# Two-layer attention, recurrence and expert kernel: router chain, tail order, context sums on VectorE, and a Newton reciprocal root

## The edit

Seven pieces:

- The reciprocal root for the first sequence's norm is computed on VectorE, by a shift, a subtraction from a constant and three Newton steps, where ScalarE took a square root and VectorE refined its reciprocal. Its rows are normalised at place 30 of the plan, not 35.
- The second half of layer 0 is finished by VectorE from PSUM; ScalarE's copy of it is gone.
- The normalised rows are released to TensorE in four parts of four tiles; the router's logits of the second sequence start behind each part.
- The gate chain writes its choices as bf16 at once; one product and one subtraction become one operation. The places come from TensorE ready summed (`places1`, in place of `counts` for layer 1), and VectorE reads them in PSUM.
- The four products with `W_omega` go ahead of the counts on TensorE (order 1, 2, 3, 0), and VectorE evacuates them ahead of the choice of slots.
- The four parts of the context and their squares are added on VectorE, and TensorE takes one product a column block where it took four.
- In the tail, the weighting of the experts' rows and the first residual sums are put between other steps, and the last four tiles are finished and stored in two parts.

```diff
...
           16: [("combine", 0)], 19: [("combine", 1)], 21: [("gate", 0), ("gate", 1)], 25: [("finish", 0)], 26: [("finish", 1)],
-          28: [("norm", 0)], 33: [("root",)], 35: [("norm", 1)], 39: [("x_turn", 0)], 41: [("x_turn", 1)], 45: [("logits1",), ("scale",)]}
+          28: [("norm", 0)], 30: [("norm", 1)], 39: [("x_turn", 0)], 41: [("x_turn", 1)], 45: [("logits1",), ("scale",)]}
 MAX_TILES = ((3, 0, 2, 1), (7, 4, 6, 5))
...
                 sp.dma_start(yb[:, tiles, :], ys[1][T + c * S:T + (c + 1) * S, :].rearrange("(n p) d -> p n d", p=P)).then_inc(ld_y1[c], 16)
-            for c in range(4):
-                sp.wait_ge(Z["x2_done"], c + 1)
-                sp.dma_start(out_t[:, 4 * c:4 * c + 4, :], x1[:, 4 * c:4 * c + 4, :]).then_inc(Z["out_done"], 16)
-            sp.wait_ge(Z["out_done"], 64)
+            for i, (t0, t1) in enumerate(((0, 4), (4, 8), (8, 12), (12, 14), (14, 16))):
+                sp.wait_ge(Z["x2_done"], i + 1)
+                sp.dma_start(out_t[:, t0:t1, :], x1[:, t0:t1, :]).then_inc(Z["out_done"], 16)
+            sp.wait_ge(Z["out_done"], 16 * 5)
...
             def sqrt_of(times):
-                tiles = (slice(0, QT), slice(QT, NT), slice(0, NT))[times - 1]
+                tiles = (slice(QT, NT), slice(0, NT))[times - 1]
                 act.wait_ge(Z["sqrt_in"], times)
...
                         gate_half(0, step[1])
-                    elif step[0] == "root":
-                        sqrt_of(1)
                     elif step[0] == "scale":
...
                 act.copy(attnT[:, 512 * c:512 * c + 512], psM[:, c % 2, :]).then_inc(Z["aT_sb"], 1)
-            for c in range(2, 4):
-                act.wait_ge(Z["s_ps"], c - 1)
-                act.copy(s_sb[:, 4 * c:4 * c + 4, :], psM[:, c % 2, :].rearrange("p (n d) -> p n d", d=D)).then_inc(Z["s_done"], 1)
-            sqrt_of(2)
+            sqrt_of(1)
             for c in range(2, 4):
...
                     elif (e, k) == (6, 3):
-                        act.activation(cosT, ctxT[:, 2, :], ACT.Square).then_inc(Z["sq_done"], 1)
+                        act.activation(sinT, ctxT[:, 2, :], ACT.Square).then_inc(Z["sq_done"], 1)
                     elif (e, k) == (6, 5):
-                        act.activation(sinT, ctxT[:, 3, :], ACT.Square).then_inc(Z["sq_done"], 1)
+                        act.wait_ge(Z["sum_in"], 2)
+                        act.activation(tmpB, ctxT[:, 3, :], ACT.Square).then_inc(Z["sq_done"], 1)
                     elif (e, k) == (7, 1):
...
             act.copy(sums[:, 1, :], psO[:, 512:1024]).then_inc(Z["sum_sb"], 1)
-            sqrt_of(3)
+            sqrt_of(2)
...
                 tiles = slice(QT * b, QT * b + QT)
-                dve.tensor_scalar(rstd[:, 0, tiles], mv[:, tiles, 1], EPS, None, ALU.add).then_inc(Z["sqrt_in"], 1)
+                if b == 0:
+                    root_by_steps(tiles)
+                else:
+                    dve.tensor_scalar(rstd[:, 0, tiles], mv[:, tiles, 1], EPS, None, ALU.add).then_inc(Z["sqrt_in"], 1)
...
-                dve.wait_ge(Z["sqrt_out"], b + 1)
-                refine(slice(QT * b, QT * b + QT))
+                if b == 1:
+                    dve.wait_ge(Z["sqrt_out"], 1)
+                    refine(slice(QT, NT))
                 dve.wait_ge(Z["scattered"], 32 * NT)
...
                                             ALU.subtract, ALU.mult)
-                ins.then_inc(Z["xn1_ready"], 1)
+                    if n % 4 == 3:
+                        ins.then_inc(Z["xn1_ready"], 1)
...
+            def root_by_steps(tiles):
+                var, half, inv, t = (rstd[:, i, tiles] for i in range(4))
+                link(dve.tensor_scalar(var, mv[:, tiles, 1], EPS, None, ALU.add))
+                link(dve.tensor_scalar(half.bitcast(I32), var.bitcast(I32), 1, None, ALU.logical_shift_right))
+                link(dve.tensor_scalar(inv.bitcast(I32), half.bitcast(I32), -1.0, float(0x5F3759DF), ALU.mult, ALU.add))
+                for _ in range(3):
+                    link(dve.scalar_tensor_tensor(t, inv, -0.5, inv, ALU.mult, ALU.mult))
+                    link(dve.tensor_tensor(t, t, var, ALU.mult))
+                    link(dve.scalar_tensor_tensor(inv, t, 1.5, inv, ALU.add, ALU.mult))
...
             assert next(choice, None) is None and next(positions, None) is None
-            dve.wait_ge(Z["s_done"], 2)
             for c in range(2, 4):
-                link(finish(0, c))
+                tiles = slice(4 * c, 4 * c + 4)
+                dve.wait_ge(Z["gated"], 2)
+                dve.wait_ge(Z["s_ps"], c - 1)
+                link(dve.tensor_tensor(ya[:, tiles, :], ya[:, tiles, :], psM[:, c % 2, :].rearrange("p (n d) -> p n d", d=D), ALU.mult))
+                link(dve.tensor_tensor(x1[:, tiles, :], x1[:, tiles, :], ya[:, tiles, :], ALU.add))
             norm_moments(1)
...
             link(dve.tensor_tensor(R[0], R[1], over_experts(r_[1]), ALU.mult))
-            first_max(R[0], r_[0], R[2], R[4], r_[4])
-            link(dve.tensor_tensor(R[4], R[2], R[0], ALU.mult))
-            link(dve.tensor_tensor(R[1], R[0], R[4], ALU.subtract))
-            first_max(R[1], r_[1], R[3], R[4], r_[4])
-            dve.tensor_copy(sel_b[:, 0, :, :], R[2])
-            dve.tensor_copy(sel_b[:, 1, :, :], R[3]).then_inc(Z["selb_ready"], 1)
+            chosen = [sel_b[:, 0, :, :], sel_b[:, 1, :, :]]
+            first_max(R[0], r_[0], chosen[0], R[4], r_[4])
+            link(dve.scalar_tensor_tensor(R[1], chosen[0], 0.0, R[0], ALU.is_equal, ALU.mult))
+            first_max(R[1], r_[1], chosen[1], R[4], r_[4])
+            dve.sem_inc(Z["selb_ready"], 1)
+            link(dve.scalar_tensor_tensor(R[3], chosen[0], 0.0, chosen[1], ALU.is_equal, ALU.mult))
             dve.wait_ge(Z["pre_ps"], 2)
-            pre = [R[5], R[6]]
-            tot = [R[7], R[8]]
-            dve.tensor_copy(rt[:, 5:9, :, :], psM[:, 1, :].rearrange("p (a n e) -> p a n e", a=4, e=E)).then_inc(Z["pre_sb"], 1)
-            dve.wait_ge(Z["pre_sb"], 2)
-            def pair(a):
-                return a.rearrange("p (g i) e -> p g i e", i=2)
-            for a in range(2):
-                ins = dve.tensor_tensor(pair(pre[a])[:, :, 1, :], pair(pre[a])[:, :, 1, :], pair(tot[a])[:, :, 0, :], ALU.add)
-            link(dve.tensor_tensor(pair(R[9])[:, :, 0, :], pair(tot[0])[:, :, 0, :], pair(tot[0])[:, :, 1, :], ALU.add))
-            link(dve.tensor_scalar(pair(R[9])[:, :, 0, :], pair(R[9])[:, :, 0, :], float(C1), None, ALU.min))
-            link(dve.tensor_tensor(pair(pre[1]), pair(pre[1]),
-                                   pair(R[9])[:, :, 0, :].unsqueeze(2).to_broadcast([P, G1, 2, E]), ALU.add))
-            dve.scalar_tensor_tensor(R[4], pre[0], 1.0, R[2], ALU.add, ALU.mult)
-            link(dve.scalar_tensor_tensor(R[10], pre[1], 1.0, R[3], ALU.add, ALU.mult))
-            link(dve.scalar_tensor_tensor(R[10], R[2], 0.0, R[10], ALU.is_equal, ALU.mult))
+            pre = [psM[:, 1, 128 * a:128 * a + 128].rearrange("p (n e) -> p n e", e=E) for a in range(2)]
+            total = psM[:, 1, 256:384].rearrange("p (n e) -> p n e", e=E)
+            link(dve.tensor_scalar(R[7], total, float(C1), None, ALU.min))
+            dve.scalar_tensor_tensor(R[4], pre[0], 1.0, chosen[0], ALU.add, ALU.mult)
+            link(dve.tensor_tensor(R[6], pre[1], R[7], ALU.add))
+            link(dve.scalar_tensor_tensor(R[10], R[6], 1.0, R[3], ALU.add, ALU.mult))
             link(dve.tensor_tensor(R[4], R[4], R[10], ALU.add))
...
                                   R[4][:, n:n + 2, :].unsqueeze(3).to_broadcast([P, 2, E, C1]), ALU.is_equal).then_inc(Z["oh_ready"], 1)
+                if n == 0:
+                    dve.tensor_copy(R[5], pre[0]).then_inc(Z["pre_sb"], 1)
...
+            dve.wait_ge(Z["om_ps"], 4)
+            for c in range(4):
+                dve.scalar_tensor_tensor(tmpA[:, 512 * c:512 * c + 512], psE[:, c // 2, 512 * (c % 2):512 * (c % 2) + 512], vecs[:, 0:1],
+                                         pscale[:, 512 * (c % 2):512 * (c % 2) + 512], ALU.add,
+                                         ALU.mult).then_inc(Z["om_done"], 1)
...
             slots = C[:, C_SLOT:C_SLOT + NT * E].rearrange("p (n e) -> p n e", e=E)
+            dve.wait_ge(Z["pre_sb"], 2)
             for a in range(2):
-                picked(r_[2 + a], R[2 + a], pre[a], R[4])
-                link(dve.tensor_tensor(R[10], pre[a], slots, ALU.add))
-                picked(r_[6 + a], R[2 + a], R[10], R[4])
+                picked(r_[2 + a], chosen[a], R[5 + a], R[4])
+                link(dve.tensor_tensor(R[10], R[5 + a], slots, ALU.add))
+                picked(r_[6 + a], chosen[a], R[10], R[4])
                 link(dve.tensor_scalar(r_[5], r_[2 + a], float(C1), None, ALU.is_lt))
...
-            for c in range(4):
-                dve.wait_ge(Z["om_ps"], c + 1)
-                dve.scalar_tensor_tensor(tmpA[:, 512 * c:512 * c + 512], psE[:, c // 2, 512 * (c % 2):512 * (c % 2) + 512], vecs[:, 0:1],
```

(103 more changed lines are left out.)

## What the kernel has to compute

```python
# x: (2, 1024, 128) f32
xn = layernorm(x)
s = causal_attention(xn, WQ, WK, WV, WO)             # 16 heads of 8
g = silu(moe_top2(xn, gate, w1, w2, w3))             # 8 experts, inner 512
x = x + s * g
xn = layernorm(x)
# layer 1, branch s: a recurrence over the sequence
phi = cumsum((xn @ W_omega.T + b_omega) * exp(log_scale) / sqrt(t), axis=1)
re, im = xn * cos(phi), xn * sin(phi)
mr, mi = cumsum(re) / t, cumsum(im) / t
ctx = concat([re, im, mr*cos(phi) + mi*sin(phi), mi*cos(phi) - mr*sin(phi)])   # 512 wide
s = gelu(layernorm(ctx) * gamma_beta @ W1.T + b1) @ W2.T + b2
# layer 1, branch g: 8 groups of 256 tokens, 8 experts, capacity 64 a group
raw = softmax(xn @ router)
m1, m2 = one_hot(first max), one_hot(second max)     # of the 8 experts
p1 = cumsum(m1) - m1                                 # place in the expert's slots
p2 = cumsum(m2) - m2 + min(sum(m1), capacity)        # as m1 is cut at the capacity
g = silu(dispatch to slots, gelu(X @ w0) * (X @ w1) @ wo, combine by the gates)
x = x + s * g
```

## Where the time went without the edit

| what | value |
|---|---|
| time, median of 3 runs | 677.25 us (674.18 to 678.84) |
| the profiled execution's own time | 678.03 us |
| its span | 676.2 us |
| mean granted clock of TensorE | 0.946 |
| busy TensorE / VectorE / ScalarE / GpSimd | 89% / 71% / 49% / 23% |
| chain that ended last, by engine | TensorE 69%, VectorE 21%, ScalarE 4%, issue 4% |

### Its profile

The page is one execution under the profiler, slowest core; times in us unless marked ns, Lnnn a source line. Parts: engine busy times, 40 slices in busy tenths (PEclk is TensorE's granted clock), DMA queues, the critical chain, the costliest instruction groups (busy, mean ns, idle before and its releaser), DMA issues.

```text
span 676.2 us, 12466 instructions
## 1 busy us (share of the span) xinstructions
PE 604.2 (89%) x4259; PEld 370.3 (55%) x4260; DVE 477.6 (71%) x1160; ACT 329.6 (49%) x586; POOL 156.7 (23%) x146
## 2 busy tenths in 40 slices
PE   2888999999999998999999987836899979999995
PEld 1524644435454446999999534333446636656553
DVE  7799889999988986555555883047888667832438
ACT  1742466666757666555555586530323612352232
POOL 2000000000234330333333100000078868322200
PEclk9868899999999999999999997966989989999999
DMA  8980606060731531111110520160012143210312
GB/s 183 246 279 3 226 2 197 2 197 22 193 85 45 150 104 34 48 48 47 49 49 25 141 60 1 34 218 0 1 42 64 21 122 101 87 37 17 102 39 63
DMA packets 53676, 57.20 MB, mean 85 GB/s; under 512 B 8634, under 2 KB 37338, under 8 KB 53578
## 3 DMA queue, kind: packets, MB, share of 16 engines
q1 hardware_dynamic: 49294, 49.73, 26.2%
q0 software_dynamic: 4320, 6.81, 3.1%
q10 hardware_dynamic: 12, 0.01, 0.0%
HBM read 42.19 MB, written 18.85 MB: 90 GB/s over the span
## 4 chain that ended last, share of the span: by engine, by line
PE 69%; DVE 21%; ACT 4%; issue 4%; DMA 1%; SPq 0%; ACTq 0%; DVEq 0%; PEldq 0%
PE banks L1480 10%; PE banks L1601 9%; PE banks L1542 7%; PE banks L1726 6%; PE banks L1559 6%; PE banks L1492 5%; PE banks L1715 5%; PE banks L1712 4%; DVE banks L1071 3%; PE banks L1771 3%; DVE mpart L1074 3%; ACT arena L692 2%; PE banks L1545 2%; DVE mpart L1069 1%; PE banks L1424 1%
## 5 line engine op out<-in xcount | busy, mean ns | idle before, releaser
L692 ACT ACTIVATE arena<-banks 128x512 f32<-128x512 f32 (+1 forms) x304 | 156.3, 585 | 103.2 <-PE banks L1545 59.0
L1542 PE MATMUL banks<-arena 128*128 128x512 bf16 (+3 forms) x384 | 118.2, 335 | 9.6 <-ACT arena L692 6.0
L1559 PE MATMUL banks<-arena 96*128 96x512 bf16 (+3 forms) x384 | 121.3, 347 | 4.6 <-DVE mpart L1071 2.5
L1074 DVE TENSOR_REDUCE mpart<-banks 128x1 f32<-128x512 f32 x128 | 85.9, 685 | 9.3 <-PE banks L1559 8.7
L1071 DVE CUSTOM_DVE_ANT_0 banks<-banks,arena 128x512 f32<-128x512 f32 (+1 forms) x128 | 78.9, 637 | 9.1 <-PE banks L1559 6.7
L1480 PE MATMUL banks<-arena 128*128 128x128 f32 x624 | 76.3, 275 | 1.0 <-ACT arena L642 1.0
L1480 PEld LDWEIGHTS banks<-arena 128*128 128x128 f32 x624 | 72.8, 192 | 1.5 <-ACT arena L642 1.5
L1601 PE MATMUL banks<-arena 128*9 128x512 f32 (+3 forms) x768 | 72.9, 499 | 0.0
L739 ACT ACTIVATE arena<-banks 125x512 f32<-125x512 f32 (+2 forms) x48 | 28.6, 596 | 84.3 <-PE banks L1712 72.8
L1542 PEld LDWEIGHTS banks<-arena 128*128 128x128 bf16 x384 | 38.3, 101 | 57.1 <-issue 26.1
L543 POOL DMA_INDIRECT slots<-rows_a,posn x16 | 15.5, 967 | 193.9 <-PE banks L1542 184.8
(11 more groups left out here) (268 smaller groups left out, 900.2 us busy)
## 6 DMA issues: line engine op xcount, KB each, us to landing
k_parts<-arena SPq DMA_DIRECT2D x6, 768.0 KB, 7.9
arena<-in_L_ffn_experts_w_dram SPq DMA_DIRECT2D x2, 2048.0 KB, 10.9
arena<-results SPq DMA_DIRECT2D x8, 512.0 KB, 7.0
arena<-k_parts SPq DMA_DIRECT2D x7, 576.0 KB
arena<-q_parts SPq DMA_DIRECT2D x28, 144.0 KB
arena<-in_L_ffn_w_kernel_dram SPq DMA_DIRECT2D x8, 344.0 KB, 3.3
slots<-in_pad_rows_dram SPq DMA_DIRECT2D x1, 2535.0 KB, 10.9
arena<-slots SPq DMA_DIRECT2D x39, 65.0 KB, 1.8
```

The lines of the kernel that those rows point to most:

```text
L692: act.activation(Pr[:, r % 4, heads[0]:heads[-1] + 1, 0:n], ring_e[e % 3][:, 0:len(heads) * n].rearrange("p (j c) -> p j c", j=len(heads)) ...
L1074: ins = dve.tensor_reduce(part, ps[:, 0:n], AX_X, ALU.max)
L1542: ins = pe.matmul(ring_e[e % 3][:, at * n:at * n + n], QK[:, slot, j, 1, P * kt:P * kt + P], QK[:, slot, j, 0, q:q + n], start=True, stop= ...
L1559: ins = pe.matmul(ps[:, at * n:at * n + n], QK[0:TALL, slot, j, 0, P * i:P * i + P], QK[0:TALL, slot, j, 1, 512 * half:512 * half + n], st ...
```

## On the chip

Faster: a run takes 2.8% less time than it did.

The changed kernel takes 658.49 us (median of 4 runs, 656.93 to 659.01) where the kernel before takes 678.02 us (4 runs, 674.18 to 678.84): a ratio of 0.9719, 95% interval 0.9677 to 0.9761, so 19.5 us or 2.8% faster. The forecast was 660 us, 654 to 667; it was worked out from 677.25 us, the median of the kernel before at that time.

A forecast was written before the change was run, and what follows sets the result against it. Nothing was taken to bound the kernel as a whole; each stretch has its own last engine. Terms 3.5 + 8.3 + 3 + 2.8 = 17.6, cut to 17.2 us for a lower dispatch clock, gave 660 us, range 654 to 667.

The forecast's parts named there:

- The root on VectorE: First sequence's norm: ScalarE's two table loads go and TensorE's 3.93 us idle behind them; Newton steps fit on VectorE; 3.5 us.
- The router: Second layer's router: dispatch starts near 464.2 instead of 472.53, through four shorter waits or chains; 8.3 us.
- the residual sum from PSUM: Router's start: VectorE takes the second half's attention output from PSUM without waiting for two ScalarE copies; about 1.6 us.
- halves of transposes and logits: Router: transposes and logits in halves overlap the norm and the copies; 1.8 us.
- the shorter chain: Router's gate chain: loses a copy of 0.69 us and about seven small operations; 2 us in all.
- having the W_omega products out of the way: Router: four products of 6.11 us between counts and dispatch run during the gate chain, ending about when it does.
- kept back 0.4 us: Held back from the 17.6 us sum for a lower clock at the dispatch, leaving 17.2 us.
- The experts and the slot scatters: Behind the router: VectorE's work behind the one-hots keeps its length, so both move by the same 8.3 us.
- The sums on VectorE: Context's sums: moment blocks of 3.57 us fall to a quarter, 5.3 us off TensorE, 2.3 given back; net 3.
- The tail: Kernel's end: weighted rows move into earlier gaps, the last tiles go in halves; 2.8 us.
- the gelu: Tail: named with TensorE's last layer as what sets the end once VectorE's late work is moved.

The follow-up runs named there:

- router's front: Changed kernel with ScalarE copying the second half's attention output again, and TensorE waiting for all eight normalised tiles and both copies before the logits; 661.33 us.

## Review

### Why the prediction was right, and which term was mis-sized

**Main cause.** No single piece makes the 19.5 us; shorter waits between engines and less work on TensorE, in four places, add up to it, and the router is the largest. The profile puts 7.8 us into the router, from layer 0's end to VectorE's taking of the first expert product, 6.9 us into the last part of layer 0's attention, 2.6 us into the experts, and 3.0 us into the tail with its store; 0.9 us of spread ahead of all changed code goes against them. The pieces undone one at a time cost 4.9 us (root back on ScalarE), 4.3 (old tail), 2.8 (router's front), 2.4 (order of the products with W_omega) and 2.0 (sums back on TensorE), 16.4 us together. Counted by each variant's ratio to the kernel before they are 3.9, 4.5, 1.9, 2.6 and 2.4 us, each uncertain by about 4 us, so the shares rest on the stretches of the profiles. VectorE's shorter choice chain was not undone; in the trace the stretch from reading the logits to the first one-hot fell from 10.12 to 7.89 us.

**The root on VectorE: right in kind, half the size.** The prediction saw ScalarE's two table loads and TensorE's 3.93 us of idle time behind them, and counted 3.5 us. The last part of layer 0's attention became 6.9 us shorter, and grew by 6.7 us when the root was put back on ScalarE at its old place. The step that missed was taking the idle time as the whole price. Behind it TensorE ran the next 7 us at a granted clock of 0.55, mostly its lower level of 1.2 GHz; sixteen products took 3.18 us there and 1.69 us in the changed kernel, where the clock stayed at 1.00. ScalarE's exponentials then waited for TensorE in turn (3.05 us at 415.40). The Trainium skill, page "TensorE: Matmul & The Clock Gate", part 1 on the clock gate, says that an array which has stood idle goes back to 1.2 GHz; the trace agrees here, with 0.55 behind 3.93 us, but at the tail of the kernel before the clock was still 1.00 behind 3.05 us. On VectorE itself the Newton steps are not faster: the rows of the norm begin 8.52 us behind the first residual sum, where they began 7.59 us behind it. What they save is ScalarE's time, and TensorE's behind it.

**How the 6.7 us divide.** A square root of eight spare columns on ScalarE, with its result unused and the Newton steps kept, cost 3.05 us in the stretch: two loads of 1.28 us, an idle time of 3.02 us, and a granted clock of 0.53 over 3.5 us, then 0.98. There the low clock added nothing to the idle time in the end: the changed kernel's TensorE waits 1.01 us a little later for VectorE's rows (at 410.71), and with the spare root this wait is gone. The other 3.7 us belong to ScalarE having to take part in the norm: a wait of 0.92 us for VectorE between the two loads, an idle time of 3.93 us, and a clock of 0.50 and then 0.62 over 7 us. The later place of the norm's rows, which was undone along with the root, shows no part in it, as VectorE began them 0.03 us behind the root's last operation. The Trainium skill, page "ScalarE: Activation LUTs", section "What ACT_TABLE_LOAD costs", gives about 1283 ns for the load and about 1380 ns more for a drain with each change of set. The first figure is the 1.28 us of the rows; here the first load began 0.02 us after the last exponential ended and the next operation followed 0.01 us behind the load, so no drain of that length shows in this run.

**The router: right for the dispatch, a little long for what follows.** Forecast 8.3 us sooner for the dispatch and all behind it; it was 8.8 us at the dispatch, 9.3 at TensorE's first expert product, 7.8 where VectorE takes that product, and 6.9 at the slot scatters. The parts came close: 1.4 us for the residual sum from PSUM (forecast 1.6), 2.0 for halves of transposes and logits (1.8), 2.2 for the shorter chain (2), and the remaining 3.1 (2.9) from having the W_omega products out of the way. What fell off behind is the lower clock at the dispatch, for which the prediction kept back 0.4 us: the dispatch ran at a clock of 0.65 in its first 4.2 us and took 15.70 us, not 13.98. That is not a fixed price. In the variant with only the tail's old order, so with the same instructions up to there, it took 14.00 us at a clock of 1.00. When the W_omega products were put back behind the counts, the dispatch started 4.34 us later and took 13.98 us, and the whole lost only 2.4 us.

**The experts and the slot scatters were to move by the router's 8.3 us: near for their starts, not for what came of it.** The scatters started 12.9 us earlier on the span (492.13 and 479.22) and ended 9.8 us earlier (546.32 and 536.51), and the loads for expert 4 wait for them. The 3.1 us between are two pauses of GpSimd, at 520.43 and 524.13, of 0.91 and 2.75 us where 0.30 is the rule. TensorE waited 4.45 us for expert 4's weights before and 1.08 us after. Timeline of TensorE, the kernel before and the changed one:

```profile
552.79 2.07 PE L1712 MATMUL banks<-arena 128*125 128x512 f32 x2 [4.45 <-DMA arena<-in_L_ffn_w_kernel_dram]
```

```profile
542.35 1.12 PE L1757 MATMUL banks<-arena 128*125 128x512 f32 x2 [1.08 <-DMA arena<-in_L_ffn_w_kernel_dram]
```

The experts had used up the difference already: in expert 2 of the changed kernel TensorE halts for 3.41 us and then runs at a clock of 0.54 over 6 us, and experts 2 and 3 take 8.1 us more than before. With its scatters as they were, expert 4 could have started only 1.08 us sooner, so most of this comes back as a shorter wait (6.3 us less from expert 3 to expert 4, with the lower clock behind the old wait). The prediction foresaw neither; that they cancel to within 2 us is luck. The pauses of GpSimd stand at the same halt, so its price may be larger: an estimate from their 3.1 us is that expert 4 could have begun about 3 us sooner without it.

**The sums on VectorE: right.** Forecast 5.3 us off TensorE, 2.3 given back, 3 net. The blocks went from 3.57 to 1.00 us each, the part from expert 5's last piece to the transposes of the sums became 3.2 us shorter (43.82 and 40.64), 3.0 with what the additions cost ahead of it, and with the sums put back on TensorE it took 3.2 us more.

**The tail: right.** Forecast 2.8 us; 2.6 in VectorE's stretch and 0.4 in the smaller last store. In the changed kernel TensorE's products stand on the chain up to 649.9 us and 4.6 us of VectorE follow; the gelu, which the prediction named beside them, is not on it. Undoing it cost 4.3 us, more than it seemed to give, since the last sixteen products ran at a granted clock of 0.63 there and took 1.1 us longer than in the kernel before.

**The total.** 17.2 us were forecast, from 677.25 us, and 19.5 measured, from 678.02 us; so 660 us is missed by 1.5 us, and 0.8 us of the 2.3 between the two gains is the kernel before itself. The root's term was 3.4 us short; 0.9 us of spread, 0.5 us of the router and 0.4 us of the experts lie on the other side, and 0.2 us of the tail and the 0.4 us kept back on the same. The experts' 2.6 us are 3.0 of the sums and 1.4 at their front, less the 1.8 that the halt and the shorter wait leave.

### What to carry to other kernels

Where an engine off the path makes TensorE stand idle for some microseconds, price the idle time and then the products behind it at the lower clock, less the waits that the delay swallows: here 3.93 us of idle time cost 6.7 us, and 3.02 us cost 3.05. One small function from another table in a stream of exponentials costs two loads, and about twice as much if it also waits for another engine between them; twelve VectorE operations of 0.17 us were far cheaper. Before adding up gains, look for a later wait on a slower background task, as these scatters: it swallows a delay ahead of it and can swallow a gain.

### What the runs showed of the hardware

The same dispatch of 32 products took 13.98 to 17.04 us in eight profiled kernels, 14.00 and 15.70 us with the same instructions ahead of it. Of those two, the granted clock in the first 4.2 us of the dispatch was 1.00 and 0.65; in the slower one it had been at 1.00 in the 3.8 us ahead and fell again. The same holds for the last sixteen products of the old tail: behind an idle time of 3.05 us in two kernels they took 2.05 us at a granted clock of 1.00 and 3.13 us at 0.63. So an idle time of this length is followed by the lower clock in some executions and not in others. The difference is as large as several of the effects here, and an edit worth 2 us ahead of such a place can arrive as nothing or as double.

In the changed kernel and all its six variants TensorE halts within expert 2, behind the fourth of its six pieces, for 1.4 to 3.4 us, with ScalarE and VectorE idle just before; in the kernel before it does not. Timeline of the changed kernel, SyncE, VectorE, ScalarE and TensorE:

```profile
515.86 0.28 SPq L510 DMA_DIRECT2D arena<-in_L_ffn_wo_kernel_dram  x1
515.86 0.69 DVE L1369 COPY arena<-banks 128x512 f32<-128x512 f32 x1 [7.70 <-remote]
517.98 0.60 ACT L733 ACTIVATE arena<-banks 125x512 f32<-125x512 f32 x1 [5.45 <-remote]
518.63 1.12 PE L1757 MATMUL banks<-arena 128*124 128x512 f32 x2 [3.41 <-issue]
```

The copy's idle time is 7.68 to 7.73 us in all seven, and 3.66 us at the same place of the kernel before. It waits for the signal of the group of products that TensorE's rows show as ended at 511.8 us. The load on SyncE waits for the same signal, and both go at 515.86 us; in the other six they go within 0.01 us of each other too. So it is the signal that came 4 us late, and not VectorE that was slow. TensorE's next piece waits for ScalarE's operation, which ends at 518.58 us. The pauses of GpSimd named above follow the halt in all seven kernels, and are absent in the kernel before. No wait in the program answers to the late signal, and the halt is there without VectorE's additions and with either order of the router. Its cause stays open.
